# The prologue rearranged: tokens loaded in three parts, first keys and queries split ahead of the rest

## What was changed

The tokens `x` arrive in three transfers (groups 0 and 1; 2 and 3; 4 to 7) in place of two (group 0; 1 to 7), the second after the context of batch 1, the third after the key transfers of batch 0. VectorE's prologue is put in another order: moments and norm of group 0, keys, queries of batch 0, then the rest. The transfers that spread and stack the first queries are issued by ScalarE. The moments of groups 4 to 7 move to chunks 3, 4, 5 and 7 of batch 0, and the norm of group 6 moves from GpSimd to VectorE at chunk 10. TensorE turns group 0 between the second and third key projection, group 1 after the three values. Of the five steps that run alone (three values, the queries of batches 0 and 1), the queries of batch 0 now come first; before, two values came first.

```diff
@@ -81,7 +81,8 @@
     QB = 4
     NQ = QB * SQ
     QSTEPS = B // QB
-    DVE_NORMS = 4
+    DVE_NORMS = [0, 1, 2, 3, 6]
+    POOL_NORMS = [4, 5, 7]
     FC = F // P
     CAP = B * SQ
     ROW = D + 2
@@ -114,7 +115,10 @@
     STEP_AT = [0, 1, 2, 4, 4, 5, 8, 8, 9, 10, 12, 12, 13, 14, 17, 19]
     IN_LAST = [s in FINISH for s in STEPS]
-    ALONE = PREPARE[7:9] + [("first query", n) for n in range(2)] + PREPARE[9:]
+    ALONE = [("first query", 0), ("value", 0), ("value", 1), ("first query", 1), ("value", 2)]
+    X_PARTS = [(0, 2), (2, 4), (4, QSTEPS)]
+    LATE_MOMENTS = {3: 4, 4: 5, 5: 6, 7: 7}
+    LATE_NORMS = {10: 6}
     FIRST_STEPS = [s if s in PREPARE else ("norm", QSTEPS - len(FINISH) + FINISH.index(s)) for s in STEPS]
     assert len(STEPS) == len(STEP_AT) and len(STEPS) % 2 == 0 and QSTEPS - len(FINISH) == 2
...
@@ -425,10 +430,14 @@
                 sp.dma_start(w_nat[:, n, :], w).then_inc(w_loaded, 16)
             load_ctx(0, 0)
             sp.dma_start(mask_u8[:], mask).then_inc(mask_loaded, 16)
-            for h in range(2):
-                part = slice(0, QB) if h == 0 else slice(QB, B)
+
+            def load_x(h):
+                part = slice(X_PARTS[h][0] * QB, X_PARTS[h][1] * QB)
                 sp.dma_start(x_all[:, part, :], x[part].rearrange("b q d -> q b d")).then_inc(x_loaded[h], 16)
+
+            load_x(0)
             load_ctx(1, 1)
+            load_x(1)
             sp.dma_start(gate_sb[:], gate_w).then_inc(gate_loaded, 16)
             def fill_rows(b):
@@ -465,10 +474,8 @@
                                  q_rep[h * R:(h + 1) * R, :, :].bitcast(F32)).then_inc(q_stacked, 16)
             sp.wait_ge(cleared, 3)
-            sp.wait_ge(q_stack_cleared, 2)
             stack_keys(0, 0)
-            spread_queries(0)
-            stack_queries(0, 0)
+            load_x(2)
             spread_queries(1)
             sp.wait_ge(fill_step, 2)
             sp.dma_start(expert_rows[E * CAP:E * CAP + P, :], fill[:]).then_inc(spare_rows_filled, 16)
@@ -580,15 +587,23 @@
             nc.gpsimd.iota(base_i[:], pattern=[[CAP, E]], base=0, channel_multiplier=0).then_inc(ids_step, 1)
             nc.gpsimd.iota(home_i[:], pattern=[[B * SQ, TOP]], base=0, channel_multiplier=1).then_inc(ids_step, 1)
             nc.gpsimd.iota(tile_i[:], pattern=[[1, NT]], base=0, channel_multiplier=0).then_inc(ids_step, 1)
-            for r in range(2, DVE_NORMS):
+            for r in range(2, 4):
                 invert_deviations(r)
-            for r in range(DVE_NORMS, QSTEPS):
-                invert_deviations(r)
+
+            def late_norm(r):
                 pool.wait_ge(rstd_ready, r + 1)
                 for j in range(QB):
                     b = r * QB + j
                     nc.gpsimd.tensor_scalar(normed[r][:, j, :], x_all[:, b, :], moments[:, b, 0:1],
-                                            rstd[:, b:b + 1], ALU.subtract, ALU.mult).then_inc(normed_ready, 1)
+                                            rstd[:, b:b + 1], ALU.subtract, ALU.mult).then_inc(normed_ready_pool, 1)
+
+            invert_deviations(4)
+            late_norm(4)
+            invert_deviations(5)
+            invert_deviations(6)
+            late_norm(5)
+            invert_deviations(7)
+            late_norm(7)
             def invert_deviation(f):
@@ -675,7 +690,10 @@
             def turn_tokens(into, r):
-                pe.wait_ge(normed_ready, QB * (r + 1))
+                if r in DVE_NORMS:
+                    pe.wait_ge(normed_ready, QB * (DVE_NORMS.index(r) + 1))
+                else:
+                    pe.wait_ge(normed_ready_pool, QB * (POOL_NORMS.index(r) + 1))
                 for j in range(QB):
                     last = nc.tensor.transpose(into[:, j * SQ:(j + 1) * SQ], normed[r][:, j, :],
                                                ident[0:SQ, 0:SQ])
@@ -766,16 +784,17 @@
             for k in range(KSTEPS):
                 pe.wait_ge(ctxT_ready, k + 1)
                 project_k(scores[:, FIRST_KEYS_IN[k], :], k).then_inc(keys_projected, 1)
+                if k == 1:
+                    turn_tokens(scores[:, 0, :], 0).then_inc(xT_in_psum, 1)
             pe.wait_ge(mask_cast, 1)
             pe.wait_ge(o_cleared, 1)
             nc.tensor.transpose(o_sum[0:SQ, 448:448 + B], mask_rows[:], ident[0:B, 0:B]).then_inc(mask_in_psum, 1)
             for step, (name, k) in enumerate(ALONE):
                 if (name, k) == ("first query", 0):
-                    for r in range(2):
-                        turn_tokens(scores[:, r, :], r).then_inc(xT_in_psum, 1)
                     pe.wait_ge(xT_ready, 1)
                 into_scratch(name, k, 0, 0, None, (step % 2, step // 2))
+            turn_tokens(scores[:, 1, :], 1).then_inc(xT_in_psum, 1)
             pe.wait_ge(xT_ready, 2)
             pe.wait_ge(k_split, KSTEPS)
             pe.wait_ge(mask_ready, 1)
@@ -928,17 +947,39 @@
                 act.wait_ge(gate_diff_ready, f + 1)
                 nc.scalar.activation(gate_exp[:], gate_diff[:], ACT.Exp).then_inc(gate_exp_ready, 1)
+            def take_tokens(r):
+
+                act.wait_ge(xT_in_psum, r + 1)
+                nc.scalar.copy(xT[:, r * NQ:(r + 1) * NQ], scores[:, r, 0:NQ]).then_inc(xT_ready, 1)
+
+            def spread_first():
+
+                act.wait_ge(q_split, 1)
+                for t in range(4):
+                    act.dma_start(q_rep[t:P:4, :, :].bitcast(F32), q_parts[:, t // 2, :].bitcast(F32)).then_inc(q_spread, 16)
+
+            def stack_first():
+
+                R = 4 * DH
+                act.wait_ge(q_stack_cleared, 2)
+                act.wait_ge(q_spread, QS)
+                for h in range(HG):
+                    act.dma_start(q_stack[0][h * R:(h + 1) * R, h, :, :].bitcast(F32),
+                                  q_rep[h * R:(h + 1) * R, :, :].bitcast(F32)).then_inc(q_stacked, 16)
+
+            take_tokens(0)
             for step, (name, k) in enumerate(ALONE):
-                if (name, k) == ("first query", 0):
-                    for r in range(2):
-                        act.wait_ge(xT_in_psum, r + 1)
-                        nc.scalar.copy(xT[:, r * NQ:(r + 1) * NQ], scores[:, r, 0:NQ]).then_inc(xT_ready, 1)
+                if (name, k) == ("value", 0):
+                    spread_first()
+                if (name, k) == ("value", 2):
+                    stack_first()
                 if name == "value":
                     act.wait_ge(scratch_filled, step + 1)
                     nc.scalar.copy(v_ones[0][:, k * KC:(k + 1) * KC, :, 0:2 * DH],
                                    scratch[:, step % 2, :].rearrange("p (t n d) -> p t n d", t=KC, n=PAIRS)
                                    ).then_inc(scratch_emptied[step % 2], 1)
                 take(name, k, 0, None, step, step % 2)
+            take_tokens(1)
             def attend(b):
                 for c in range(CHUNKS):
@@ -1044,8 +1085,9 @@
             def moments_of(r):
-                if r < 2:
-                    dve.wait_ge(x_loaded[r], 16)
+                for h, (start, stop) in enumerate(X_PARTS):
+                    if r == start:
+                        dve.wait_ge(x_loaded[h], 16)
                 for b in range(r * QB, (r + 1) * QB):
                     ins = nc.vector.bn_stats(stats[:, b, :], x_all[:, b, :])
                 ins.then_inc(stats_ready, 1)
@@ -1065,20 +1107,20 @@
             dve.wait_ge(mask_loaded, 16)
             nc.vector.tensor_copy(mask_rows[:], mask_u8[:]).then_inc(mask_cast, 1)
             moments_of(0)
+            first_norm(0)
+            first_keys(0)
+            first_keys(1)
+            split_queries(0, divmod(ALONE.index(("first query", 0)), 2)[::-1])
+            first_keys(2)
             moments_of(1)
-            for k in range(KSTEPS):
-                first_keys(k)
-            for r in range(2):
-                first_norm(r)
-            for r in range(2, QSTEPS):
-                moments_of(r)
-                if r == 3:
-                    for n in range(2):
-                        split_queries(n, divmod(ALONE.index(("first query", n)), 2)[::-1])
-            for r in range(2, DVE_NORMS):
-                first_norm(r)
             dve.wait_ge(mask_in_psum, 1)
             nc.vector.tensor_copy(mask_f[:], o_sum[0:SQ, 448:448 + B]).then_inc(mask_ready, 1)
+            moments_of(2)
+            first_norm(1)
+            split_queries(1, divmod(ALONE.index(("first query", 1)), 2)[::-1])
+            moments_of(3)
+            for r in range(2, 4):
+                first_norm(r)
             dve.wait_ge(ids_step, 4)
             nc.vector.tensor_copy(expert_ids[:], expert_ids_i[:]).then_inc(ids_step, 1)
@@ -1208,6 +1250,10 @@
                         clip(b, c - 1)
                     elif later(b):
                         clip(b - 1, CHUNKS - 1)
+                    if isinstance(b, int) and b == 0 and c in LATE_MOMENTS:
+                        moments_of(LATE_MOMENTS[c])
```

(5 more changed lines are left out.)

## The program it belongs to

```python
x   = x + xattn(layernorm(x), ctx, ctx, mask, W_q, W_k, W_v, W_o)   # x 32x100x128, ctx 32x1444x128
x   = x + ffn(layernorm(x), gate_w, w1, w2)                         # 8 experts, top 2, hidden 512
# xattn: q = layernorm(x) @ W_q.T, k = ctx @ W_k.T, v = ctx @ W_v.T, 16 heads of 8
#   scores = clip(q k / sqrt(8), -50, 50); attn = exp(scores) / sum; out = (attn @ v) @ W_o.T
```

## The kernel as it stood

| | |
|---|---|
| Time, median of 3 (lowest, highest) | 1108.33 us (1107.67, 1108.5) |
| Span of the profiled execution | 1107.9 us |
| TensorE, VectorE, ScalarE, GpSimd busy | 93%, 69%, 69%, 22% |
| First score matmul of batch 0 starts | 41.90 us |
| Granted TensorE clock, mean of the span | 0.966 |
| Granted clock, 0 to 14, 14 to 26, 26 to 42, 42 to 70 us | 1.00, 0.73, 0.50, 0.91 |
| VectorE, moments of one group of four batches | 0.87 us statistics, then 0.38 us aggregates |
| VectorE, the two instructions that split 512 first keys | 0.66 us and 0.69 us |
| GpSimd, inverse deviations of one group | 0.23 us and 1.06 us |
| VectorE, norms of two groups (eight batches) | 2.13 us |
| First keys projected into PSUM (TensorE, all three) | 10.02 to 14.01 us |
| Batch 0 turns the tokens of groups 2, 3, 4, 5 at | 51.02, 55.41, 57.82, 63.57 us |
| Waits of TensorE up to 75 us, the longest | 11.3 us (ended by VectorE's `mask_f`), 9.6 us (ended by the first norms) |

### Its profile

How to read it: one execution, slowest core, us unless ns; L and a number is a source line. 1 busy time by engine, 2 the same in 40 slices (tenths; PEclk the granted TensorE clock), 3 DMA queues, 4 the chain that set the end, 5 groups by cost and what they waited for, 6 DMA issues and landing times.

```text
span 1107.9 us, 32396 instructions
## 1 busy us (share of the span) xinstructions
PE 1029.4 (93%) x10544; PEld 756.1 (68%) x10545; DVE 759.5 (69%) x2084; ACT 769.2 (69%) x1088; POOL 245.8 (22%) x324
## 2 busy tenths in 40 slices
PE   4599999999999999999999999999999999499990
PEld 2477776777677777676777777777677776299980
DVE  3557777777777777777777777777777777444433
ACT  1487777777877777787777787777777777144430
POOL 2711111111111111111111111111111111145454
PEclk8699999999999999999999999999999999699995
DMA  6645555555545545555555555555555544022216
GB/s 177 199 150 169 169 168 169 170 169 174 170 171 169 171 164 167 170 171 172 172 172 173 173 172 174 174 174 174 174 174 174 174 155 143 23 70 65 61 47 178
DMA packets 144308, 172.71 MB, mean 156 GB/s; under 512 B 32224, under 2 KB 88548, under 8 KB 144276
## 3 DMA queue, kind: packets, MB, share of 16 engines
q1 hardware_dynamic: 139380, 165.67, 45.5%
q0 software_dynamic: 4896, 6.63, 2.2%
HBM read 36.83 MB, written 22.08 MB: 53 GB/s over the span
## 4 chain that ended last, share of the span: by engine, by line
PE 90%; DMA 3%; SPq 2%; DVE 1%; issue 1%; ACT 1%; POOL 0%; POOLq 0%; DVEq 0%; ACTq 0%
PE scores L735 31%; PE o_sum L747 26%; PE scratch L672 7%; PE scratch L661 7%; PE scores L854 5%; PE scores L865 5%; PE scratch L656 4%; DMA x_all<-in_x_dram 1%; PE scratch L708 1%; SPq L528 1%; PE scratch L666 1%; SPq L447 1%; PE scratch L713 1%; ACT probs L949 1%; PE scratch L729 1%
## 5 line engine op out<-in xcount | busy, mean ns | idle before, releaser
L949 ACT ACTIVATE probs<-scores 128x800 f32<-128x800 f32 (+1 forms) x640 | 615.0, 974 | 166.4 <-PE scores L735 163.5
L735 PE MATMUL scores<-q_stack,k_stack 128*128 128x400 f32 x1536 | 414.3, 379 | 14.2 <-DVE mask_f L1081 11.3
L1094 DVE TENSOR_SCALAR probs<-probs 128x800 f32<-128x800 f32 (+1 forms) x640 | 396.2, 654 | 19.3 <-ACT probs L949 14.8
L735 PEld LDWEIGHTS scores<-q_stack,k_stack 128*128 128x128 f32 x1536 | 247.5, 189 | 115.0 <-issue 103.8
L747 PE MATMUL o_sum<-probs,v_both 128*17 128x200 f32 x6144 | 316.0, 335 | 0.1
L747 PEld LDWEIGHTS o_sum<-probs,v_both 128*17 128x17 f32 x6144 | 151.0, 97 | 132.4 <-issue 72.5
L615 POOL DMA_INDIRECT expert_rows<-rows,row_atu x64 | 75.6, 1182 | 405.4 <-DVE row_atu L1191 357.8
L672 PE MATMUL scratch<-w_turned,ctxT 128*128 128x128 f32 x768 | 102.1, 276 | 0.0
L672 PEld LDWEIGHTS scratch<-w_turned,ctxT 128*128 128x128 f32 x768 | 100.5, 193 | 0.2 <-ACT q_full L917 0.2
L1007 DVE CAST k_hi<-k_full 128x512 fp32r<-128x512 f32 (+1 forms) x93 | 38.3, 412 | 81.8 <-ACT k_full L913 81.8
L1032 DVE COPY v_both<-scratch 128x512 f32<-128x512 f32 x93 | 64.4, 692 | 41.3 <-PE scratch L672 41.3
(11 more groups left out here) (145 smaller groups left out, 771.6 us busy)
## 6 DMA issues: line engine op xcount, KB each, us to landing
k_stack<-k_hi SPq DMA_DIRECT2D x192, 256.0 KB, 2.5
k_stack<-k_lo SPq DMA_DIRECT2D x192, 256.0 KB, 2.6
expert_rows<-fill SPq DMA_DIRECT2D x32, 406.2 KB
xT_and_ctx<-in_ctx_dram SPq DMA_DIRECT2D x16, 704.0 KB
ctx_nat<-in_ctx_dram SPq DMA_DIRECT2D x16, 704.0 KB
q_rep<-q_parts SPq DMA_DIRECT2D x128, 50.0 KB, 1.9
q_stack<-q_rep SPq DMA_DIRECT2D x128, 50.0 KB
v_both<-expert_rows SPq DMA_DIRECT2D x57, 65.0 KB, 1.8
```

Of the source, the lines that this page charges most:

```text
L735: last = nc.tensor.matmul(score_banks(c)[:, m, :], k_stack[p][:, g, t * P:(t + 1) * P], q_stack[p][:, :, g, :], start=True, stop=True)
L949: nc.scalar.activation(probs_of(c), score_banks(c), ACT.Exp, scale=SCALE).then_inc(exp_ready, 1)
L1094: nc.vector.tensor_scalar(chunk, chunk, LOW, HIGH, ALU.max, ALU.min).then_inc(probs_ready, 1)
```

## A guess before measuring

A prologue chain through VectorE's wait for x, not an engine, was taken as the bound. 1108.3 - 16 (earlier scores) + 2 (TensorE's waits in batch 0) = 1094.3; predicted 1094.5 us, 8 in 10 between 1091.5 and 1099.

## Timing with the edit

New time over old: 0.9978, so close to no change.

| | before | after |
|---|---|---|
| Time, median (lowest, highest) | 1108.86 us (1107.67, 1110.69), 12 runs | 1106.25 us (1105.15, 1107.5), 12 runs |
| Span of the profiled execution | 1107.9 us | 1104.9 us |
| First score matmul of batch 0 starts | 41.90 us | 33.80 us |
| TensorE turns the first sums of batch 0 (in chunk 4 of batch 1) | 80.81 us | 78.21 us |
| Time between these two | 38.9 us | 44.4 us |

The ratio is 0.9978, 95% interval 0.997 to 0.9986: faster by 0.2%, 2.6 us, where about 14 us had been forecast. The table tells where they went. Batch 0 started 8.1 us sooner, not 16, and then took 5.5 us longer than before. 8.1 - 5.5 = 2.6 us is what both the place of the first sums (80.81 against 78.21) and the medians show; the spans of the same two executions differ by 3.0 us.

The account below looks back on a forecast made before the run.

Parts of the forecast that it names:

- the 16 us forecast: Prologue: the first score matmul of batch 0 was to start 16 us sooner, near 26 instead of 41.90 us.
- the 2 us allowed for: Batch 0: the forecast sum added 2 us; TensorE was to wait a microsecond or two for GpSimd's norms.
- VectorE's wait for the large part of x holds the key splits, the transfers and the first score: Prologue: VectorE waits for x until 19.65 us, keys ready since 10 to 14; first score only at 41.90.
- Scores begin near 26: Prologue: x lands 10.0, query split ends 17.0, spread lands 21.4, stack lands 26; scores 16 us sooner.
- Keys, mask, group 1's norm and the tokens' copy end by about 25: Prologue: these other preparations were to end before the stack lands at 26, by about 25 us.
- The first queries' transfers are issued by ScalarE and so leave SyncE's queue: Prologue: ScalarE issues the spread in 2.5 us, landing 1.9 later at 21.4; the stack takes 2.5 to issue.
- Some is given back in batch 0; VectorE's 6.2 us fit: Batch 0: four moments and one norm add 6.2 us to VectorE's 15.55 in 28, making 21.8; small waits.
- GpSimd's norms come about in time; TensorE may wait a microsecond or two: Batch 0: group 4 ready some 15 us after first score (needed after 15.9), group 5 some 23 (after 21.7).
- Later batches carry the gain to the end unchanged: After batch 0: batches bound by TensorE, 28.00 of 28 us, were to keep the whole gain.
- The strongest rival: Prologue and batch 0: x's third part and GpSimd's late norms cost over 16 us, about 1112; slower: chance 0.02.

## Looking back

### Why the prediction was wrong

The change made the kernel faster by 2.6 us (1106.25 against 1108.86, ratio 0.9978); 14 us had been forecast, a time of 1094.5. **The main cause of so small a gain: 5.5 of the 8.1 us that the prologue gained were given back in batch 0, because GpSimd's norms of the token groups came too late there and TensorE, whose stream is strictly ordered, waited for them.** Batch 0 is measured here from its first score matmul to the turning of its first sums. With the moments that feed GpSimd taken at chunks 0 to 3 instead of 3 to 7, and nothing else changed, batch 0 went from 44.4 to 39.4 us and the kernel to 1100.53 us; with two of GpSimd's three norms moved to VectorE and the moments left late, to 41.2 us and 1101.94 us. The second cause is that the prologue gained only half of the 16 us forecast. Against the forecast this is the larger miss: of nearly 12 us, 7.8 are a first score that came late, 3.5 what batch 0 lost beyond the 2 us allowed for, and the rest is the kernel before, which measured 1108.86 us over 12 runs and 1108.33 over the three that the sum started from.

- *VectorE's wait for the large part of x holds the key splits, the transfers and the first score.* Right. With x in parts and the first keys and queries ahead, the first score moved from 41.90 to 33.80 us, and TensorE's 11.3 us wait for VectorE vanished; in its place stands one of 8.1 us for the stacked queries.
- *Scores begin near 26.* Wrong, by 7.8 us, and the miss can be followed along the chain. Twice the bytes of the first part of x landed at 11.1 instead of 10.0. The query split ended at 18.9 instead of 17.0. The spread had landed at 24.0 instead of 21.4, after 2.99 us for its last transfer rather than 1.9. Of this about 1 us may be the execution: in the four other kernels, alike up to this point in VectorE's work, the query split ended between 17.8 and 18.4. The step that failed worst is the last: the stack was to take 4.6 us (2.5 to issue, 2 to 2.5 to land) and took 9.5, which is 4.9 of the 7.8. Its time had been carried over from a kernel in which these transfers ran over DMA engines that had little else to do (busy 0.18 of the time there, and the last stack transfer landed in 1.9 us). Here they ran beside the tail of the key transfers and 800 KB of x: from 24 to 26 us the engines moved 376 GB/s, and the last stack transfer took 6.82 us. With the third part of x issued behind the queries it took 3.44, and the kernel 1103.51 us. So the third part of x cost 3.4 us of this step, and the rest is put down to the key transfers without a run that shows it.
- *Keys, mask, group 1's norm and the tokens' copy end by about 25.* Wrong for the copy, though it did not bind here. ScalarE copies group 1's tokens only after it has issued the stack, and TensorE waits for that copy before its first score; it ended at 28.40 us, so a faster landing of the stack alone could not have brought the start below that.
- *The first queries' transfers are issued by ScalarE and so leave SyncE's queue.* They did: issuing began at 18.95 us while SyncE went on issuing keys until 25. But the last transfer of the spread took 2.99 us to land and that of the stack 6.82, against 1.9 each in the kernel before. The Trainium skill, "DMA: Bandwidth & Descriptors", section "Issuing engines are not separate DMA queues", says that transfers started by different engines "ultimately run on the same 16 DMA engines and interleave with each other". By that, giving the queries to ScalarE's queue saves their place behind SyncE's key issues but not the traffic. The trace agrees.
- *Some is given back in batch 0; VectorE's 6.2 us fit.* Right about VectorE: it was busy 20.34 of the 28 us from 42 to 70 (forecast 21.8), and the batch got shorter, by 3.2 us, when it was given two more of the norms.
- *GpSimd's norms come about in time; TensorE may wait a microsecond or two.* The mechanism was right, the size was not, and this is the step that failed in batch 0. TensorE waited 3.8 us: group 4's norm ended 17.0 us after the first score (forecast 15), group 5's 25.6 us (forecast 23), and they were wanted 16.2 and 22.9 us after it. What was left out altogether is what a wait costs afterwards: TensorE's clock was granted at 0.59 and 0.66 for the 4.5 us that followed the 2.8 us wait, worth another 1.7 us by estimate from these figures. In the run with the moments early, the wait and the loss of clock went together, so the two are not separated by a run.
- *Later batches carry the gain to the end unchanged.* Right: TensorE is busy 28.00 of 28 us there in both kernels, and the 2.6 us seen at 78 us are the 2.6 us of the medians (3.0 in the spans of the two profiled executions).
- *The strongest rival, about 1112 us if the third part of x and GpSimd's late norms eat more than the gain.* The time did not come out there, but both mechanisms were at work: the third part of x cost 3.4 us ahead of the first score, GpSimd's late norms some 5 us inside batch 0. The range, 1091.5 to 1099, allowed for neither at that size.

With both causes taken out (x's third part issued ahead of the keys, moments at chunks 0 to 3), the kernel took 1099.33 us, just above the range. Some 4 us of start remain between its first score at 30.33 us and the forecast 26: there the spread of the queries took 4.84 us to land, behind the key transfers, and the copy of group 1's tokens ended at 28.71 us, so that even an instant stack would not have brought the start below that. No run took the key transfers away, so their share was read from the traces and not isolated.

### What to carry to other kernels

When work is taken out of a prologue and put into a steady stage, ask not only whether the engine that gets it has room (VectorE had), but when the slowest engine behind it, here GpSimd at up to 5.3 us for four small norms, will be done relative to the first strictly ordered use. Put the feeding step as early as the data allows. And a transfer's latency read from a quiet stretch is not its latency once an earlier start puts it beside other traffic: order large loads that nobody needs yet behind the small ones that hold the start.

### What the runs showed of the hardware

- A small transfer of one queue is slowed by a large one of another: the same stack transfer (50 KB) took 6.82 us from the last issue to landing with 800 KB of x issued amid it (6.2 and 7.6 us in two other kernels with that order), and 3.44 us with x issued behind it (3.00 with x ahead of the keys).
- GpSimd's norm of one batch (100x128, SBUF to SBUF) took between 0.79 and 1.85 us in the changed kernel, up to 2.28 in the kernel before. Four of them took 3.21 us while VectorE computed statistics, 3.4 to 3.8 us, in the same two kernels, where VectorE was busy less than half of the time, and 5.0 to 5.3 us beside a denser stream of VectorE's clips, key splits and copies. The Trainium skill, "SBUF — State Buffer", section "Who interferes with whom", says that some VectorE instructions (a copy, cast or tensor_scalar in a 2-port mode, or one with two SBUF inputs while GpSimd reads SBUF) and GpSimd contend for a shared port pair. The durations agree with that; no run here separates it from other reasons.
- After a wait of 2.8 us TensorE's granted clock was 0.59 over the next 2.5 us and 0.66 over the 2 us after that; after one of 3.4 us, with the third part of x issued later, it was 0.50 over 6 us; after one of 0.9 us it was still 1.00 (51.8 to 53.8 us). Where the long wait was gone, the stretch from 59.5 to 62 us was granted 1.00.
- The same unedited steps of the prologue, such as the end of the first query split, came at 17.76 us in one execution and 18.92 us in another (the changed kernel's own), so a first score that moves by a microsecond shows nothing by itself.
